# Row statistics of three layer norms: from batch-norm passes on VectorE to squares with an accumulator on ScalarE, with centred output weights

## The edit

The statistics of the three layer norms leave VectorE's batch-norm instructions. ScalarE squares the rows with an accumulator that sums them; the constant eps enters as a bias of the square. For y the mean is zero, because the rows of the output weights are centred once, on the chip; the mean of x1 is then that of x, which ScalarE sums with a copy (x_means). The sum of f2 comes out of the product that makes it. The normalisation of y and the addition of x are one instruction. The head norm's scale and eps move into ScalarE's square and a constant column, which takes away a small VectorE operation. The first part and the FIR are issued as before, except for wo_centred, which stands on VectorE between them. Each queue is written out as a list of calls in the place of the conditions on n; the pieces that remain keep their order.

```diff
             def o_square(n):
                 act.wait_ge(s["o2"], n * 1 + 1)
-                act.activation(osq, o2, ACT.Square).then_inc(s["osq"], 1)
+                act.activation(osq[:, :, 0:DK], o2, ACT.Square, scale=1.0 / math.sqrt(DK)).then_inc(s["osq"], 1)
...
+            def y_squares(n):
+                act.wait_ge(s["ymm"], n + 1)
+                act.wait_ge(s["r1"], n)
+                for j in range(2):
+                    last = act.activation(squares[:, j, :], y_bank(n)[:, D * j:D * j + D], ACT.Square, bias=eps_root[:, :], scale=1.0 / ROOT,
+                                          accum_out=sums[:, 0, j:j + 1])
+                last.then_inc(s["y_sums"], 1)
+
+            def x_means(n):
+                act.wait_ge(s["x_in"], 32 * n + 32)
+                act.wait_ge(s["xT"], n)
+                for j in range(2):
+                    last = act.activation(xn2[:, j, :], x_in[:, j, :], ACT.Copy, scale=-1.0 / D, accum_out=shift[:, 0, j:j + 1])
+                last.then_inc(s["x_mean"], 1)
+                act.wait_ge(s["x_mean"], 2 * n + 1)
+                act.activation(shift[:, 1, :], shift[:, 0, :], ACT.Identity, bias=eps_root[:, :], scale=1.0 / ROOT).then_inc(s["x_mean"], 1)
+
+            def x_squares(n):
+                act.wait_ge(s["x_mean"], 2 * n + 2)
+                act.wait_ge(s["x1"], n + 1)
+                act.wait_ge(s["xT"], n)
+                for j in range(2):
+                    last = act.activation(xn2[:, j, :], x1[:, n % 2, j, :], ACT.Square, bias=shift[:, 1, j:j + 1], scale=1.0 / ROOT,
+                                          accum_out=sums[:, 1, j:j + 1])
+                last.then_inc(s["x_sums"], 1)
+
+            def f_squares(n):
+                act.wait_ge(s["f2"], 3 * n + 2)
+                act.wait_ge(s["y_out"], n)
+                for j in range(2):
+                    last = act.activation(t3[:, j, :], f2[:, j, :], ACT.Square, bias=shift[:, 3, j:j + 1], scale=1.0 / ROOT,
+                                          accum_out=sums[:, 2, j:j + 1])
+                last.then_inc(s["f_sums"], 1)
...
+# one step of ScalarE's queue in the loop (here chunk 4's statistics)
+            r_tanh(3); off_out(5); oT_out(4); silu(12, 0); square(12, 2); f_squares(2); ktok_out(5); silu(12, 3); state_out(4); square(12, 3)
+            k_relu(3); x_means(4); y_squares(4); values(5); tap(13, 1); gram_out(12, 0); tap(13, 0); u_out(5); silu(13, 1); x_squares(4); k_square(3)
+            gram_out(12, 1); low_out(6); xf_out(4); o_square(5); tap(13, 2); silu(13, 2); tap(13, 3); r_tanh(4); off_out(6); oT_out(5); silu(13, 0)
...
             def o_meansq(n):
                 dve.wait_ge(s["osq"], n * 1 + 1)
+                dve.wait_ge(s["ro"], n)
                 nc.vector.tensor_reduce(oms[:, 0], osq, AX, ALU.add).then_inc(s["oms"], 1)
-                dve.wait_ge(s["oms"], n * 2 + 1)
-                nc.vector.tensor_scalar(oms[:, 0], oms[:, 0], 1.0 / DK, EPS, ALU.mult, ALU.add).then_inc(s["oms"], 1)
...
-            def row_stats(n, i, name, src, eps, normed):
-
-                dve.wait_ge(s[normed], n * 1)
-                dve.wait_ge(s[name], n * 3)
-                for j in range(2):
-                    last = nc.vector.bn_stats(bn[:, i, j, :], src[:, j, :])
-                last.then_inc(s[name], 1)
-                dve.wait_ge(s[name], n * 3 + 1)
-                for j in range(2):
-                    last = nc.vector.bn_aggr(mv[:, i, j, :], bn[:, i, j, :])
-                last.then_inc(s[name], 1)
-                dve.wait_ge(s[name], n * 3 + 2)
-                nc.vector.tensor_scalar(ve[:, i].rearrange("p (j o) -> p j o", o=1), mv[:, i, :, 1:2], eps, None,
-                                        ALU.add).then_inc(s[name], 1)
...
+            def wo_centred():
+                dve.wait_ge(s["weights_in"], 16 * N_W)
+                for h in range(HALVES):
+                    last = nc.vector.bn_stats(wo_stats[:, h, :], w["o"][:, h, :])
+                last.then_inc(s["wo_steps"], 1)
+                dve.wait_ge(s["wo_steps"], 1)
+                for h in range(HALVES):
+                    last = nc.vector.bn_aggr(wo_mv[:, h, :], wo_stats[:, h, :])
+                last.then_inc(s["wo_steps"], 1)
+                dve.wait_ge(s["wo_steps"], 2)
+                for h in range(HALVES):
+                    last = nc.vector.tensor_scalar(w["o"][:, h, :], w["o"][:, h, :], wo_mv[:, h, 0:1], None, ALU.subtract)
+                last.then_inc(s["wo_steps"], 1)
 
             def residual(n):
-                dve.wait_ge(s["r1"], n * 1 + 1)
-                dve.wait_ge(s["x1"], n * 1)
-                row_norm(n, 0, t1, y_bank(n)[:, :].rearrange("p (j c) -> p j c", j=2), "t1")
-                dve.wait_ge(s["t1"], n * 1 + 1)
+                dve.wait_ge(s["r1"], n + 1)
                 dve.wait_ge(s["x_in"], n * 32 + 32)
                 dve.wait_ge(s["y_out"], max(n - 1, 0))
-                nc.vector.tensor_tensor(x1[:, n % 2], t1, x_in, ALU.add).then_inc(s["x1"], 1)
-
-            def x_stats(n):
-                dve.wait_ge(s["x1"], n * 1 + 1)
-                row_stats(n, 1, "st2", x1[:, n % 2], EPS, "xn2")
+                for j in range(2):
+                    last = nc.vector.scalar_tensor_tensor(x1[:, n % 2, j, :], y_bank(n)[:, D * j:D * j + D], rs[:, 0, j:j + 1],
+                                                          x_in[:, j, :], ALU.mult, ALU.add)
+                last.then_inc(s["x1"], 1)
...
                 dve.wait_ge(s["t3"], n * 1)
-                nc.vector.scalar_tensor_tensor(f2, th, 1.0, bank[6][:, :].rearrange("p (j c) -> p j c", j=2),
-                                               ALU.add, ALU.mult).then_inc(s["f2"], 1)
-
-            def f_stats(n):
-                dve.wait_ge(s["f2"], n * 1 + 1)
-                row_stats(n, 2, "st3", f2, 4 * EPS, "t3")
+                for j in range(2):
+                    last = nc.vector.scalar_tensor_tensor(f2[:, j, :], th[:, j, :], 1.0, bank[6][:, D * j:D * j + D],
+                                                          ALU.add, ALU.mult, accum_out=f_total[:, 0, j:j + 1])
+                last.then_inc(s["f2"], 1)
+                dve.wait_ge(s["f2"], 3 * n + 1)
+                nc.vector.tensor_scalar(shift[:, 3, :], f_total[:, 0, :], -1.0 / (D * ROOT), 2 * math.sqrt(EPS) / ROOT,
+                                        ALU.mult, ALU.add).then_inc(s["f2"], 1)
+                nc.vector.tensor_scalar(shift[:, 2, :], f_total[:, 0, :], -1.0 / D, None, ALU.mult).then_inc(s["f2"], 1)
```

More of the change, by code:

```diff
@@ L27 @@
+import math
 from contextlib import ExitStack
@@ L197, in build @@
         rs_a = sb("rs_a", [P, M_TILES])
-        v_c, vp, S, rest, ut, ov, o1, o2, osq, o_n, oT, k_tok = (take(U, DK) for _ in range(12))
-        x_in, t1, xn2, th, f2, t3, y_out = (take(2, D) for _ in range(7))
+        wo_stats = sb("wo_stats", [P, HALVES, 6])
+        wo_mv = sb("wo_mv", [P, HALVES, 2])
+        v_c, vp, S, rest, ut, ov, o1, o2, o_n, oT, k_tok = (take(U, DK) for _ in range(11))
+        osq = take(U, DK + 1)
+        x_in, squares, xn2, th, f2, t3, y_out = (take(2, D) for _ in range(7))
         v_o = take(U, DK)
@@ L331, in v_store @@
                             s["vb_odd_stored" if b % 2 else "vb_even_stored"], 16)
[L333 to L347, removed]
-            def window_in(m):
-                if m >= N:
-                    return
+            def window_in(m):
+                if m == 0:
+                    for par in ("even", "odd"):
+                        sp.wait_ge(s[f"xT_{par}_stored"], 16 * 2)
+                        sp.wait_ge(s[f"vb_{par}_stored"], 64 * 2)
+                    sp.wait_ge(s["fir_mm"], TILES // 2)
                 if m >= 2:
@@ L457, in solved_in, with beta_store @@
                         sp.dma_start(Y_tok4[rows, n % 2, :, HALF * half:HALF * half + HALF], src).then_inc(landed, 16)
[L459 to L462, removed]
+            def beta_store(pr):
+                if pr == 0:
+                    sp.wait_ge(s["beta_T"], PAIRS)
                 for q in range(4):
@@ L476, in _ @@
[L476 to L550, removed]
@@ L569, in _, with beta_load @@
[L569 to L573, removed]
+            def beta_load():
+                sp.wait_ge(s["beta_out"], 16 * 4 * PAIRS)
+                sp.dma_start(beta_blk, bass.AP(beta_dram.tensor, beta_dram.offset, [[HALF, P], [HALF * P, GROUPS], [1, HALF]])).then_inc(
+                    s["beta_in"], 16)
+            rows_of(0, 0); consts_load(); rows_of(0, 1); wv_load(); small_load(); wgate_load(); rows_of(1, 0); rows_of(1, 1); weight_load(0)
@@ L577, in _, with constants_set, toep_clear @@
         def _(pool):
[L578 to L586 removed]
+            def constants_set():
+                pool.memset(neg_half[:, :], -0.5).then_inc(s["half_set"], 1)
+                pool.memset(eps_root[:, :], math.sqrt(EPS) / ROOT).then_inc(s["half_set"], 1)
+                pool.memset(powers[:, 0], 0.5).then_inc(s["half_set"], 1)
```

(100 more changed lines are left out.)

975 lines of the change are left out of this document (251 added, 724 removed), and 2 rows, old and new, of the table s.

## The computation

```python
def _layernorm(x, axis=-1, eps=1e-05):
    m = jnp.mean(x, axis=axis, keepdims=True)
    v = jnp.var(x, axis=axis, keepdims=True)
    return (x - m) / jnp.sqrt(v + eps)
...
    o = p0 * local_s + p1 * local_m + p2 * local_l + p3 * delta_out + p4 * v_direct
    o = _rmsnorm(o, norm_w)
    attn = o.reshape(b, l, H * DV) @ Wo.T
...
    def ffn(x):                      # x_prev is x, one token earlier
        xr = mu_r * x + (1.0 - mu_r) * x_prev
        xk = mu_k * x + (1.0 - mu_k) * x_prev
        r = sigmoid(xr @ W_r)
        k_act = jnp.square(jax.nn.relu(xk @ W_k))
        return r * (k_act @ W_v)
...
    x = x + _layernorm(attn(_layernorm(x)))     # "y" in the kernel, result x1
    x = x + _layernorm(ffn(_layernorm(x)))      # x_normed = xn2; ffn's result is f2, its norm t3
```

## Where the time went without the edit

| | |
|---|---|
| time, median of 3 runs | 599.62 us (598.64 to 608.35) |
| span of the profiled execution | 599.7 us (the profile gives no time of its own for it beside the span) |
| PE (TensorE) busy | 503.0 us, 84% |
| DVE (VectorE) busy | 455.0 us, 76% |
| POOL (GpSimd) busy | 328.0 us, 55% |
| ACT (ScalarE) busy | 275.1 us, 46% |
| chain that ended last, by engine | PE 25%, SPq (DMA queue of SyncE) 19%, POOL 16%, DMA 12%, DVE 12%, issue 12%, ACT 3% |

### Its profile

How to read it: one execution, slowest core, us unless ns; L and a number is a source line. 1 busy time by engine, 2 the same in 40 slices (tenths; PEclk the granted TensorE clock), 3 DMA queues, 4 the chain that set the end, 5 groups by cost and what they waited for, 6 DMA issues and landing times.

```text
span 599.7 us, 23531 instructions
## 1 busy us (share of the span) xinstructions
PE 503.0 (84%) x9580; PEld 403.9 (67%) x9580; DVE 455.0 (76%) x1177; ACT 275.1 (46%) x688; POOL 328.0 (55%) x404
## 2 busy tenths in 40 slices
PE   3788859989998888699997979979788888898873
PEld 2666747757777667578876757867667667777652
DVE  5888684647787736868996898969668877988872
ACT  5788881114455535243652535445335323454211
POOL 6975105863226714673551678435677746664532
PEclk9999978999998978899998999989869998999998
DMA  9839347798333634414444433444333434432101
GB/s 287 227 79 274 119 135 179 182 216 193 61 65 66 150 62 81 80 33 92 72 88 83 80 69 59 110 92 80 68 63 61 104 69 78 88 76 63 37 17 35
DMA packets 155705, 61.09 MB, mean 102 GB/s; under 512 B 125008, under 2 KB 147408, under 8 KB 155600
## 3 DMA queue, kind: packets, MB, share of 16 engines
q1 hardware_dynamic: 155600, 59.61, 45.5%
HBM read 40.62 MB, written 18.95 MB: 99 GB/s over the span
## 4 chain that ended last, share of the span: by engine, by line
PE 25%; SPq 19%; POOL 16%; DMA 12%; DVE 12%; issue 12%; ACT 3%; POOLq 0%; DVEq 0%; ACTq 0%
PE bank L1887 5%; PE bank L1806 5%; PE bank L2030 4%; POOL seq L598 3%; SPq L457 3%; SPq L407 3%; DMA arena<-xnT_scratch 3%; DMA gram_scratch<-arena 3%; POOL seq L694 3%; POOL seq L692 2%; SPq L440 2%; POOL arena L703 2%; PE bank L1923 2%; SPq L419 2%; DVE arena L1469 2%
## 5 line engine op out<-in xcount | busy, mean ns | idle before, releaser
L703 POOL TENSOR_TENSOR arena<-arena,neg_half 128x2 f32<-128x2 f32 (+1 forms) x64 | 61.2, 957 | 130.3 <-DVE arena L1464 71.7
L1355 DVE SCALAR_TENSOR_TENSOR arena<-bank,small,arena 128x256 f32<-128x256 f32 x192 | 91.0, 480 | 11.9 <-ACT arena L963 7.4
L620 POOL TENSOR_TENSOR seq<-seq 128x256 f32<-128x256 f32 x32 | 23.3, 727 | 72.0 <-DVE seq L1329 45.4
L963 ACT ACTIVATE arena<-bank,small 128x256 f32<-128x256 f32 x64 | 30.0, 469 | 57.2 <-PE bank L1887 57.1
L1329 DVE TENSOR_TENSOR seq<-bank,seq 128x384 f32<-128x384 f32 x64 | 34.7, 555 | 27.3 <-PE bank L1806 23.4
L1806 PE MATMUL bank<-arena 128*64 128x192 f32 x512 | 48.5, 337 | 2.5 <-DMA arena<-fms 1.2
L650 POOL TENSOR_TENSOR arena<-seq,powers 128x16 f32<-128x16 f32 x16 | 46.9, 2930 | 0.0
L1887 PE MATMUL bank<-arena,w_k 128*128 128x268 f32 x128 | 39.1, 444 | 8.2 <-DMA arena<-xnT_scratch 8.2
L1806 PEld LDWEIGHTS bank<-arena 128*64 128x64 f32 x512 | 35.5, 139 | 12.6 <-issue 3.6
L2065 PE MATMUL bank<-seq,w_fk 128*128 128x256 f32 x128 | 35.1, 422 | 7.8 <-DVE seq L1507 7.7
L2030 PE MATMUL bank<-w_fv,seq 128*128 128x256 f32 x128 | 35.0, 420 | 1.8 <-issue 1.5
(11 more groups left out here) (174 smaller groups left out, 1343.3 us busy)
## 6 DMA issues: line engine op xcount, KB each, us to landing
arena<-v_scratch SPq DMA_DIRECT2D x64, 128.0 KB, 3.2
arena<-fl SPq DMA_DIRECT2D x32, 192.0 KB, 6.2
arena<-fms SPq DMA_DIRECT2D x32, 192.0 KB, 6.9
arena<-xnT_scratch SPq DMA_DIRECT2D x32, 134.0 KB, 2.7
gram_scratch<-arena SPq DMA_DIRECT2D x32, 128.0 KB, 2.4
arena<-x SPq DMA_DIRECT2D x32, 128.0 KB, 2.9
out<-arena SPq DMA_DIRECT2D x32, 128.0 KB, 2.4
xnT_scratch<-seq SPq DMA_DIRECT2D x2, 1027.0 KB, 6.8
```

Of the source, the lines that this page charges most:

```text
L703: pool.tensor_tensor(dst, src, half8 if k == U else neg_half[:, 0:k], ALU.pow).then_inc(s[dst_sem], 1)
L963: act.activation(cv[:, t], proj_bank(m, t)[:, 0:B * (C + PAD)].rearrange("p (b t) -> p b t", b=B)[:, :, PAD:], ACT.Copy, scale=conv_w[:, 1 ...
L1355: nc.vector.scalar_tensor_tensor(cv[:, t], ps[:, :, j:j + C], conv_w[:, 1 - t // 2, t % 2, j:j + 1], cv[:, t], ALU.mult, ALU.add).then_inc ...
```

## On the chip

The edit cost 0.74% of the run time.

The kernel takes 604.97 us after the change (median of 20 runs), against 599.66 us before (20 runs): a ratio of 1.0074, 95% interval 1.0045 to 1.0104. That is about 4.4 us slower. Executions of one kernel scatter by 1.5% and more; the ratio is taken over the faster ones, so it is not quite that of the two medians, and the profiled execution after (601.35 us, span 599.6 us, mean TensorE clock 0.966 of full speed, against 0.948 in the profile before) is one of the fastest, so its stages are compared here and not its whole span.

The account below looks back on a forecast made before the run. The in-order queues of TensorE and VectorE were taken to set the loop's pace, so a chunk could win back only TensorE's idle time. 599.6 - 10 (loop) - 3 (last chunks) + 2 (centring) = 588.6, so 588 us, range 569 to 605.

Parts of the forecast that it names:

- VectorE loses 4.6 us net a chunk: Chunk loop: VectorE sheds 5.1 us of statistics and additions a chunk, gains about 0.5; about 74 us of 455 in all.
- ScalarE gains 4 to 5 us a chunk: Chunk loop: six squares and two copies of 128x256, estimated at 0.4 to 0.6 us each, plus one small operation.
- Which fits in its idle time: Chunk loop: ScalarE, busy for less than half, takes the added 4 to 5 us a chunk in its idle time.
- A third of TensorE's idle time comes back, 10 us: Chunk loop: of some 2.7 us TensorE idle time a chunk, a third is won: 0.8 us in 13 chunks.
- The last chunks save about 3 us: Last chunks, where nothing overlaps: separate additions and steps fall away, saving about 3 us.
- Centring costs 2 us once: Centring the output weights adds about 2 us of VectorE work, once.
- The way named in which it could end on the other side: ScalarE's queue: squares waiting for VectorE's residual delay tap, eviction and state copies TensorE needs; 1.2 us a chunk, 606 us.

## Looking back

### Why the prediction was wrong

The prediction said 588 us (its sum was 588.6) and a gain as the likeliest case; the time was 604.97 us, at the edge of its range, and the ratio 0.74% (0.45 to 1.04%) on the other side. The step that failed is that ScalarE takes the statistics into its idle time at no cost.

The main cause: in the first half of the loop ScalarE's queue works in one unbroken burst in each step, and three of the four moved pieces were put inside it, ahead of the scaled copies of v that the scan's next step waits for. In one step the burst grew from 6.8 to 9.8 us, and those copies ended 5.3 us after the start of the state copy in place of 3.3. In six of the first eight steps VectorE's first operation of the scan started within 0.1 us of their end, 1.5 to 4.8 us after TensorE's product that it also needs was ready, and the residual stood behind it in the queue; before the change that operation waited for TensorE. VectorE, which in the profile before the change never stood still for these copies, waited 13.3 us for them. With nothing changed but the place of the copies that sum x (with the small operation behind them), from ahead of y's squares and the copies of v to behind both, those ended 1.1 us earlier a step, and the kernel took 597.62 us and 0.9979 of the time before (0.994 to 1.0017), so the slowdown of 1.0074 is gone with the work still on ScalarE.

The steps one by one:

- "VectorE loses 4.6 us net a chunk": the right mechanism, 3.8 us measured, or 3.9 with the centring's 1.6 us counted apart. Adding mean durations counts the overlap of neighbours twice (the two operations of x_normed have 427 ns each and take 0.73 us together in the timeline), and the mixes of each token with the one before it (L1507 before, L1163 after) went from 503 to 557 ns, 0.2 us a chunk.
- "ScalarE gains 4 to 5 us a chunk": 4.0 us. The squares took 463 to 498 ns, and each has an accumulator read of 190 to 200 ns that was not foreseen. The Trainium skill ("ScalarE: Activation LUTs", section "What ACT_TABLE_LOAD costs") puts an activation with a per-partition bias at about 280 ns plus 0.833 ns a column. An estimate from that figure is 493 ns for 256 columns and 287 ns for 8, and this case's squares of rows in SBUF agree with it: 498 and 290 ns.
- "Which fits in its idle time": this is the step that failed. The prediction put ScalarE's 4 to 5 us a chunk at no cost. The idle share of ScalarE, more than a half, is an average; before the change the idle time lay in gaps of up to 5.5 us where it waits for the projections and for VectorE's convolution, and the new pieces do not stand there. With the squares and the copy cut to 8 of 256 columns ScalarE lost 25.7 us, and the kernel was at 0.9921 (0.9878 to 0.9964), some 9 us less than with them whole: of each microsecond of that work about a third was on the path.
- "A third of TensorE's idle time comes back, 10 us": mis-sized. VectorE's share of 84% in the loop was no limit. Cutting 16.4 us of batch-norm work out of the kernel before moved it to 0.9964 (0.9919 to 1.001), which can't be told from nothing. With no statistics on any engine the ratio was 0.9845 (0.9724 to 0.9966), some 9 us, so 10 us was about all that there was to win, for statistics that cost nothing. 50 of the 61 us freed turned into waits in VectorE's own queue, for the three powers and for the copies of v, since its operations kept their order. The way through ScalarE is the smaller part of that: with no statistics at all VectorE still waited 33.9 us for the powers, where it was 47.7 us after the change.
- "The last chunks save about 3 us": half of that. From the end of the last chunk's output projection to the end of its last addition it was 24.3 us before and 22.8 us after. In chunks 9 to 14 the chain from the output projection to the residual became 1.3 us shorter (normalisation and addition are one operation), but the one from the residual to the transposes of its norm 0.9 us longer, and the time from one chunk to the next stayed at 17.9 to 18.0 us.
- "Centring costs 2 us once": its six operations keep VectorE busy for 1.6 us, but the time shows nothing of it. Without it the kernel had a ratio of 1.0103 (1.0057 to 1.0148), no better than with it.
- The way named in which it could end on the other side had the right engine, and pieces held up behind the new ones. The means and the victims were others: it named squares that wait for the residual, and those waits were 1.3 us in all, where it was the length of the new work itself; and it named tap, eviction and state copies that TensorE needs, where it was the copies of v that VectorE needs. So its 606 us, close to what was measured, came by another path. Its price was 1.2 us a chunk; measured were some 0.4 us from one chunk to the next in chunks 2 to 7, and 1.2 us against the kernel with narrow squares.

The part of the change that pays was also measured: only y's statistics on ScalarE, with the centred weights and the fused residual, and the statistics of x1 and f2 left on VectorE, ran in 594.73 us, 0.9907 (0.9864 to 0.9949). The centring takes away y's mean for 1.6 us of VectorE once, and normalisation and addition become one; the other two norms only change an engine, with a handover more. From the residual to the transposes it took 4.9 us with all three moved and 4.5 us with y's alone.

The Trainium skill ("Perfetto Trace Analysis", section "Optimizing Scalar/DVE Operations") says that moving work from VectorE to ScalarE may make sense where VectorE is saturated. By these runs VectorE, busy for 84% of the loop's stretch, was not yet saturated: its relief alone brought nothing that could be measured.

What stays open: whether all squares behind the value copies, or a queue of VectorE put in order anew for the later powers, would reach the 0.9845 of the kernel without statistics. Neither was tried. In the run with the moved copy of x both the copies of v and y's power came earlier; how much of its gain goes by the scan and how much by the residual is open. The change as it is was not run again on the chips of the later kernels. Why the kernel without the centring came out no faster than with it, and 0.3% above it in the median ratio, is not settled either; the intervals overlap.

### What to carry to other kernels

A half-idle engine with an in-order queue is no free room: find its burst in the timeline, see which piece in it the longest loop waits for, and put new work behind that piece. Price the relief of an engine first by a run in which its work is narrowed and nothing is moved; if that gives nothing, as here, look to algebra that removes work or shortens a chain (here y's centred norm). When a tuned order is kept and the producers change engines, expect the freed time to come back as waits at the consumers.

### What the runs showed of the hardware

- An accumulator output is a second instruction: 190 to 200 ns on ScalarE (ACTIVATION_READ_ACCUMULATOR), 81 ns on VectorE (DVE_READ_ACCUMULATOR).
- Short rows save less than their length: a batch-norm pass over 8 columns took 156 ns and over 256 columns 414 ns; a square with a bias and an accumulator 290 and 498 ns, both with the same accumulator read behind it.
